# Another order of the stages of a three-block program: weight splits, layer norm rows, preparations, rough scores and the second local block

## The chip, the cores and the metric

The kernel runs on one Trainium2 chip with all 8 cores, each of which executes the same instructions on its own share of the data. The metric is the device time of the slowest core, in microseconds. Before the change it is 1140.07 us, the median of 2 runs (1138.32 to 1141.83).

## What is computed

Input x is 4 sequences x 1024 tokens x 256. Two cores share a sequence, each makes half of its tokens. The whole is a local transformer of depth 2, a causal attention and the same local transformer again:

```python
x = x + 0.5 * _L0_ffn_ref(_layernorm(x), wqkv, q_scale, k_scale, wo, ln_g, ln_b, w1, b1, w2, b2)
x = x + _L0_attn_ref(_layernorm(x), Wq, Wk, Wv, Wo, q_norm_w, k_norm_w)
x = x + 0.5 * _L0_ffn_ref(_layernorm(x), ...same weights...)

# _L0_ffn_ref, for each of 2 layers (8 heads of 64, window 128):
h = shift_token(x)                       # second half of the columns from the token before
q, k, v = split(h @ wqkv)
q = l2norm(q) * qs; k = l2norm(k) * ksc; q, k = rotary_xpos(q, k)
x = x + local_attention(q, k, v) @ wo    # own and previous window, softmax
h = layernorm(shift_token(x)) * lg + lb
a, g = split(h @ w1 + b1)
x = x + (a * gelu(g)) @ w2 + b2

# _L0_attn_ref: 16 heads of 16, rmsnorm of q and k, rope, causal softmax, output through Wo
```

## The kernel before

**Tiles and blocks.** Tokens are tiles of 128. There are three blocks. `ffn1` is a `local_block` of two layers over 8 tiles each; its items are numbered 0 to 15 (8 to 15 are layer 1). `attn` is the `attention_block` over 4 pairs of tiles. `ffn2` is a `local_block` again, with items 0 to 10: tiles 2 to 7 in its first layer, 3 to 7 in its second. The four matrices of a layer are split into a high and a low part, so that a product is three passes (L714, L715, L716).

**Stages.** A block is a list of stages, each with an item. In a local block: X and XN are the statistics and the scale of the first layer norm, RT and RS the load of the rotary tables and their scaling (L1208, L1213 on GpSimd), H the shift and the transpose of a tile, A1 the product with wqkv and what VectorE and GpSimd make of it (L1228, L1236, L1241: add, inverse root, scale), A2 the transposes of q and k, S the rough scores of four pairs of heads with their row maxima on VectorE (L743, L1111), M the maxima, C the transposed scores and probabilities and weights on v, PV the normalised output (L1034), D1 its transpose and D2 the product with wo, E1, EN and E2 the second layer norm (statistics, L1143, transposes), FA and FB the product with w1 and the activation, F2 the product with w2. In attn: L1, L2 and N the layer norm, A1 the products with Wq, Wk, Wv and the rmsnorm, P the parts of q and k (L2105), A2 their transposes, V, M, C, PV as above with R the rough work, D, Y the product with Wo, E1 and E2 the end.

**Weights and what is done once.** WD n is a weight load that SP issues (L623), WS n its split on ScalarE (L917) and then VectorE (L1060). There are 3 slots for staged pieces, so WD n is placed right behind WS n-3. SET is what GpSimd fills once in a block: in the local block qB and kB (L1199, L1200), in attn v and qT (L2060, L2061). ONCE fills qk_parts, W and WO are the splits of attn's weights (L1808, L1809, L1920, L1921 and L1813, L1926).

**Order.** Every engine runs one program that takes steps of the three blocks in turn. The time of an item is its stage's time plus the `turns` entry of its item (pace is 1.000 everywhere), and all engines go through the same sorted list (`build_program`):

```python
for _, _, name in sorted((SCHEDULES[name]["from"] + time * SCHEDULES[name]["pace"], n, name)
                         for name, part in parts.items() for n, (time, _) in enumerate(part.timed)):
    next(programs[name])
```

The times are no times of the chip; they set only the order of the instructions on each engine. An engine does nothing for a stage in which it has no part. A block's program runs from its beginning to its first stage at that stage's turn. For attn on SP these are all the loads of its weights, tables and x:

```python
wait_for_room(sp)
load(0)
for n, name in enumerate(("Wq", "Wk")):
    load_once(w_in, wqk_in[:, :, n * D:(n + 1) * D], w[name].rearrange("(k p) n -> p k n", p=P))
```

They are 13 loads (L1598, L1601). SP also issues the shifts of the tiles by one token (L611, L613), of which H and E1 need one each, and it waits ahead of each for the tile's new x.

Of the kernel before, what the change touches and what calls it, by code (L numbers as in the profile page):

```python
# [2255 lines left out]
```

How the kernel before makes its waits and increments, by code:

```python
    def wait(self, engine, name):  # L86
        if self.has(name):
            engine.wait_ge(self.semaphore, self.value(name))
# [19 lines left out]
    def fill(self, engine, use):  # L108
        bank, turns = self.number[use] % len(self.banks), self.number[use] // len(self.banks)
        if turns:
            engine.wait_ge(self.freed(use), self.free_base[bank] + turns)
        elif self.held:
            engine.wait_ge(*self.held[bank])
        return self.of(use)
# [31 lines left out]
    def wait(self):  # L147
        self.engine.wait_ge(self.semaphore, self.count)
# [47 lines left out]
    def build(self, pool):  # L196
# [8 lines left out]
        chain.step(pool.affine_select(out=self.c["band"][:, :], in_=self.c["band"][:, :], compare_op=ALU.is_ge,  # L205
                                      fill=MASKED, base=P, pattern=[[-1, 2 * P]], channel_multiplier=1))
        chain.wait()
        chain.step(pool.affine_select(out=self.c["band"][:, :], in_=self.c["band"][:, :], compare_op=ALU.is_ge,
                                      fill=MASKED, base=0, pattern=[[1, 2 * P]], channel_multiplier=-1))
        chain.wait()
        pool.tensor_copy(self.c["ident_bf"][:, :], self.c["ident"][:, :])
        pool.tensor_copy(self.c["ident_r"][:, :], self.c["ident"][0:16, 0:16])
        pool.tensor_copy(self.c["band_bf"][:, :], self.c["band"][:, :])
        pool.wait_ge(self.edge_in, 16 * 3)
        pool.tensor_copy(self.c["band_edge_T"][:, :], self.room).then_inc(self.done, 1)
        pool.wait_ge(self.done, 1)
# [1 line left out]
    def wait(self, engine):  # L219
        engine.wait_ge(self.done, 1)
```

## Time and profile before

| | |
|---|---|
| median of 2 runs | 1140.07 us (1138.32 to 1141.83) |
| the profiled execution | 1151.17 us |
| its slowest core (core 1), span | 1149.4 us |
| spans of the other cores | 1131.9 to 1143.2 us |
| busy in that span: TensorE | 910.3 us (79%) |
| VectorE | 652.6 us (57%) |
| ScalarE | 517.0 us (45%) |
| GpSimd | 467.5 us (41%) |
| mean granted TensorE clock of core 1 | 0.860 of 2.4 GHz |

The profiled execution is 11.1 us above the median of the others, and 1.8 us of it lie outside the span. Busy time counts every instruction of an engine. The engines work side by side, so the chain of what ended last tells what a microsecond is worth. In the timelines, a row's bracket holds the idle time of the engine ahead of it and what ended it. Three parts of the span belong to the blocks: ffn1 to about 490 us, attn from about 425 to 790 us, ffn2 from about 765 us to the end.

### The profile page before, as it was taken

Reading aid. Unit: us, or ns where it says so; the run is one execution under the profiler, and the core shown is the slowest. Engines: PE = TensorE matmul, PEld = TensorE weight load, DVE = VectorE, ACT = ScalarE, POOL = GpSimd, SP = SyncE. Lnnn points to the kernel's source line nnn. Section 1 sums busy time; section 2 is a strip of 40 time slices with the busy share of each in tenths; the row PEclk is TensorE's granted clock in tenths of the full one; section 3 lists DMA queues with packets and bytes.
Section 4 is the critical chain, followed back from the end, with each engine's and each line's share of the span. In section 5 each row is a group of like instructions: output and inputs, shape, how many; then the busy total and the mean of one; then the engine's idle time right before and its main releaser. Section 6 shows DMA issues by size and latency. Waiting matters only on the chain.

```text
span 1149.4 us, 17101 instructions; the slowest of 8 cores (1131.9 to 1149.4 us)
## 1 busy us (share of the span) xinstructions
PE 910.3 (79%) x6022; PEld 766.8 (67%) x6022; DVE 652.6 (57%) x1832; ACT 517.0 (45%) x938; POOL 467.5 (41%) x533
## 2 busy tenths in 40 slices
PE   2369998999899895856678998993678877788996
PEld 1257887888797895855555555553557876666885
DVE  3656764655668662446687777014677434557342
ACT  2234454454465543323344766661345533334542
POOL 2775654555555531353221100026565124764121
PEclk9667787799899998787679999997789978978997
DMA  7300001000011002101000004000111110000000
GB/s 159 100 14 9 18 8 40 25 13 8 8 45 41 3 6 48 45 3 40 7 1 1 1 1 100 1 15 9 32 39 44 30 35 17 30 17 27 3 13 19
DMA packets 51236, 30.96 MB, mean 27 GB/s; under 512 B 30681, under 2 KB 46544, under 8 KB 51152
## 3 DMA queue, kind: packets, MB, share of 16 engines
q1 hardware_dynamic: 51152, 29.87, 9.8%
q8 instruction: 49, 0.80, 0.3%
q14 instruction: 35, 0.29, 0.1%
HBM read 25.73 MB, written 0.66 MB: 23 GB/s over the span
## 4 chain that ended last, share of the span: by engine, by line
PE 57%; DVE 15%; POOL 10%; issue 7%; ACT 6%; DMA 4%; SPq 2%; POOLq 0%; DVEq 0%; ACTq 0%
PE ffn_work_ps L714 9%; PE ffn_work_ps L715 8%; PE ffn_work_ps L716 8%; PE ffn_work_ps L722 5%; PE attn_st_ps L1648 4%; PE attn_o_ps L1683 3%; PE ffn_o_ps L782 3%; PE ffn_o_ps L780 3%; PE attn_s_ps L1665 3%; POOL ffn_inv L1236 2%; POOL ffn_qk_twice L1241 2%; PE ffn_st_ps L765 2%; PE ffn_st_ps L767 2%; PE ffn_st_ps L768 2%; POOL ffn_room L1228 2%
## 5 line engine op out<-in xcount | busy, mean ns | idle before, releaser
L1228 POOL TENSOR_TENSOR ffn_room<-ffn_room 128x512 f32<-128x512 f32 x53 | 68.2, 1286 | 141.5 <-DVE ffn_room L1094 141.5
L1265 POOL TENSOR_TENSOR ffn_actT_lo<-ffn_act,ffn_actT_hi 128x256 fp32r<-128x256 f32 (+1 forms) x84 | 57.5, 692 | 144.1 <-ACT ffn_actT_hi L1007 143.5
L714 PE MATMUL ffn_work_ps<-ffn_hnT_hi,ffn_w_hi 128*128 128x256 f32 (+1 forms) x336 | 100.7, 300 | 14.5 <-issue 5.1
L722 PE MATMUL ffn_work_ps<-ident,ffn_qk_twice 128*128 128x128 f32 x424 | 76.1, 348 | 42.7 <-POOL ffn_qk_twice L1241 23.6
L1241 POOL TENSOR_TENSOR ffn_qk_twice<-ffn_room,ffn_inv 128x1024 f32<-128x1024 f32 x53 | 102.2, 1948 | 2.1
L958 ACT ACTIVATE ffn_probs<-ffn_st_ps 128x512 f32<-128x512 f32 (+1 forms) x108 | 59.6, 557 | 95.3 <-PE ffn_st_ps L768 93.9
L2000 DVE CUSTOM_DVE_ANT_0 attn_s_ps<-attn_s_ps,attn_rough_mask 128x512 f32<-128x512 f32 (+3 forms) x160 | 91.2, 629 | 14.3 <-PE attn_s_ps L1665 14.2
L716 PE MATMUL ffn_work_ps<-ffn_hnT_hi,ffn_w_lo 128*128 128x256 f32 (+1 forms) x336 | 98.5, 294 | 0.0
L722 PEld LDWEIGHTS ffn_work_ps<-ident,ffn_qk_twice 128*128 128x128 f32 x424 | 65.7, 182 | 48.9 <-POOL ffn_qk_twice L1241 28.7
L715 PE MATMUL ffn_work_ps<-ffn_hnT_lo,ffn_w_hi 128*128 128x256 f32 (+1 forms) x336 | 98.1, 293 | 0.0
L1159 DVE SCALAR_TENSOR_TENSOR ffn_act<-ffn_work_ps,ffn_b,ffn_act 128x256 f32<-128x256 f32 (+1 forms) x84 | 38.6, 463 | 81.9 <-PE ffn_work_ps L716 45.7
L782 PE MATMUL ffn_o_ps<-ffn_v,ffn_probs 128*128 128x65 f32 x416 | 81.8, 287 | 0.0
L1648 PE MATMUL attn_st_ps<-attn_qT,attn_kT 128*128 128x256 f32 x288 | 77.2, 351 | 5.3 <-ACT attn_probs L1835 4.9
L767 PE MATMUL ffn_st_ps<-ffn_qA,ffn_kA 128*128 128x256 f32 (+1 forms) x216 | 80.6, 375 | 0.0
L743 PE MATMUL ffn_s_ps<-ffn_kA,ffn_qA 128*128 128x256 f32 (+1 forms) x208 | 50.2, 326 | 37.8 <-DVE ffn_top L1111 36.8
L1236 POOL TENSOR_TENSOR ffn_inv<-ffn_inv,minus_half 128x16 f32<-128x16 f32 (+1 forms) x27 | 78.2, 2897 | 2.2
L714 PE MATMUL ffn_work_ps<-ffn_wqkv_hi,ffn_hT_hi 128*128 128x512 f32 x160 | 73.3, 458 | 6.5 <-DVE ffn_hT_lo L1022 3.9
L1111 DVE CUSTOM_DVE_ANT_0 ffn_s_ps<-ffn_s_ps,band 128x256 f32<-128x256 f32 (+1 forms) x176 | 69.0, 433 | 14.5 <-PE ffn_s_ps L743 14.3
L714 PEld LDWEIGHTS ffn_work_ps<-ffn_hnT_hi,ffn_w_hi 128*128 128x128 f32 x336 | 65.0, 193 | 17.6 <-issue 6.7
L780 PE MATMUL ffn_o_ps<-ffn_v,ffn_probs 128*128 128x65 f32 x368 | 74.3, 286 | 0.0
L1648 PEld LDWEIGHTS attn_st_ps<-attn_qT,attn_kT 128*128 128x128 f32 x288 | 53.1, 204 | 29.1 <-ACT attn_probs L1835 16.9
L1835 ACT ACTIVATE attn_probs<-attn_st_ps 128x512 f32<-128x512 f32 x96 | 55.2, 596 | 37.0 <-PE attn_st_ps L1657 24.4
(206 smaller groups left out, 2704.8 us busy)
## 6 DMA issues: line engine op xcount, KB each, us to landing
ffn_staged<-in_L_ffn_wqkv SPq DMA_DIRECT2D x16, 384.0 KB, 4.6
ffn_staged<-in_L_ffn_w SPq DMA_DIRECT2D x16, 341.0 KB, 3.3
ffn_rot<-in_rope_local SPq DMA_DIRECT2D x27, 128.0 KB, 3.6
ffn_x_shift<-x_tile SPq DMA_DIRECT2D x53, 63.5 KB
ffn_staged<-in_L_ffn_wo SPq DMA_DIRECT2D x8, 256.0 KB, 4.4
ffn_staged<-in_L_ffn_w SPq DMA_DIRECT2D x4, 384.0 KB, 3.5
x_tile<-in_L_attn_x SPq DMA_DIRECT2D x8, 128.0 KB, 3.4
ffn_staged<-in_L_ffn_w SPq DMA_DIRECT2D x4, 256.0 KB, 3.8
```

The source lines that it names most:

```text
L714: eng.matmul(out, ahi, bhi, start=(k == 0), stop=False)
L715: eng.matmul(out, ahi, blo, start=False, stop=False)
L716: last = eng.matmul(out, alo, bhi, start=False, stop=(k == len(parts) - 1))
L722: last = eng.transpose(bank[0:src.shape[1], m * P:(m + 1) * P], src, c["ident"][:, :])
L767: eng.matmul(out3, kA[:, h, a, :], queries(qA, h), start=False, stop=False)
L780: eng.matmul(out[:, m, :], probs[:, (j - 1) % 2, h, P:2 * P], v1[:, of_v(j - 1), h, :], start=True, stop=False)
L782: last = eng.matmul(out[:, m, :], probs[:, j % 2, h, 0:P], v1[:, of_v(j), h, :], start=starts(j), stop=True)
L1228: eng.tensor_tensor(by_cos[:, g, :], by_cos[:, g, :], by_sin[:, g, :], ALU.add).then_inc(rope_sem, 1)
L1236: chain.step(eng.tensor_tensor(inv[:, n % 2, mine], inv[:, n % 2, mine], c["minus_half"][:, mine], ALU.pow))
L1241: eng.tensor_tensor(qk_twice[:, g], by_cos[:, g, :].rearrange("p (h a d) -> p h a d", a=1, d=HD) .to_broadcast([P, H, 2, HD]), inv[:, n % ...
L1648: last = eng.matmul(bank[:, m * PT:(m + 1) * PT], kT[:, h // 2, j * P:(j + 1) * P], qT[:, h // 2, h % 2, n % 2, :], start=True, stop=not m ...
L2000: last = eng.tensor_tensor_reduce(keys, keys, mask, 1.0, MASKED, ALU.add, ALU.max, to)
```

## The change

Only the table `SCHEDULES` changes, and so the order of the same instructions on each engine: 45 lines of it, the core of which is:

```diff
     "ffn1": {
-            ("X", -1.136), ("XN", -0.888), ("RT", 0.011), ("H", 0.593), ("RS", 0.796), ("A1", 1.105),
-            ("AN", 1.617), ("A2", 1.956), ("S", 2.307, 0), ("S", 2.498, 1), ("S", 2.583, 2), ("S", 2.839, 3),
-            ("M", 3.007), ("C", 4.335), ("PV", 4.802), ("D1", 5.190), ("D2", 5.538), ("E1", 6.029),
-            ("EN", 6.204), ("E2", 6.720), ("FA", 6.863), ("FB", 6.988), ("F2", 7.310)],
+            ("X", -1.225), ("XN", -0.888), ("RT", 0.006), ("H", 0.593), ("RS", 0.796), ("A1", 1.105),
+            ("AN", 1.617), ("A2", 1.956), ("S", 2.342, 0), ("S", 2.498, 1), ("S", 2.583, 2), ("S", 2.839, 3),
+            ("M", 3.007), ("C", 4.376), ("PV", 4.802), ("D1", 5.195), ("D2", 5.530), ("E1", 6.029),
+            ("EN", 6.275), ("E2", 6.706), ("FA", 6.863), ("FB", 6.988), ("F2", 7.312)],
-            ("qkv", 0.126, 0.435), ("o", 0.684, 5.006), ("1", 1.546, 6.009), ("2", 2.089, 7.829)],
+            ("qkv", 0.126, 0.435), ("o", 0.684, 5.006), ("1", 1.781, 6.009), ("2", 2.654, 7.829)],
-            ("TAIL", -1.500), ("SET", 1.500)],
+            ("TAIL", -1.500), ("SET", 0.778)],
...
     "attn": {
-            ("L1", 0.425), ("L2", 0.996), ("N", 1.573), ("A1", 1.847, 0), ("A1", 2.309, 1), ("P", 2.579),
+            ("L1", 0.403), ("L2", 0.677), ("N", 1.573), ("A1", 1.847, 0), ("A1", 2.309, 1), ("P", 2.579),
...
-            ("PV", 5.050, 3), ("R", 5.121, 2), ("R", 5.313, 3), ("D", 5.539), ("Y", 6.008), ("E1", 6.438),
+            ("PV", 4.987, 3), ("R", 5.189, 2), ("R", 5.313, 3), ("D", 5.540), ("Y", 6.187), ("E1", 6.438),
-            ("ONCE", -0.300), ("W", -0.200), ("SET", 2.600), ("WO", 4.200)],
+            ("ONCE", -1.269), ("W", 0.264), ("SET", 1.822), ("WO", 3.792)],
...
     "ffn2": {
-            ("XN", 1.000), ("RT", -0.250), ("RS", 0.772), ("H", 1.432), ("A1", 1.773), ("AN", 2.211),
+            ("XN", 1.000), ("RT", -0.250), ("RS", 0.772), ("H", 1.513), ("A1", 1.844), ("AN", 2.292),
...
-            ("E2", 7.547), ("FA", 7.685), ("FB", 8.323), ("F2", 9.130)],
+            ("E2", 7.571), ("FA", 7.755), ("FB", 8.316), ("F2", 9.051)],
-            ("qkv", -0.200, 0.000), ("o", 4.542, 3.488), ("1", 5.699, 5.458), ("2", 7.073, 5.759)],
+            ("qkv", -0.200, 0.000), ("o", 5.014, 3.488), ("1", 5.557, 3.854), ("2", 6.900, 6.163)],
...
-            ("TAIL", 5.300), ("SET", 2.950)],
+            ("TAIL", 5.638), ("SET", 3.205)],
```

In ffn2 nearly all stages from H to E1 come 0.07 to 0.08 later, against RS, RT and the weights, which stay or move by themselves.

What that makes of the order, by block. **ffn1, start:** on GpSimd SET moves from behind A1 0 to behind RS 0, ahead of X 2; on ScalarE and VectorE H 1 comes ahead of WS 6 to 9, and on ScalarE A1 1 ahead of WS 10 to 12. **Seam:** attn's program begins on every engine behind D2 12 instead of D2 13, W comes behind E1 13 on GpSimd and VectorE. **attn:** SET ahead of A1 0 0; L2 0 ahead of PV 15; L1 2 ahead of EN 15; WO ahead of A2 1 0; Y 1 behind C 3,0; PV 3 3 ahead of Y 2. **ffn2:** RS 1, 3, 4, 8, 9 and 10 ahead of A1 0, 2, 3, 7, 8 and 9 on GpSimd; WS 4 and 5 behind A1 3, WS 6 to 9 ahead of H 4, WS 10 to 12 ahead of A1 5; WS 19 and 20 ahead of A1 8, WS 21 and 22 behind it, and with them WD 22 to 25 ahead of RT 10 and F2 2. Elsewhere neighbours change places.

## Rows read from the trace of the kernel before

**Rows 1.** The page, section 4: the chain, shares of the span by engine.
```profile
PE 57%; DVE 15%; POOL 10%; issue 7%; ACT 6%; DMA 4%; SPq 2%; POOLq 0%; DVEq 0%; ACTq 0%
```

**Rows 2.** The chain in order of time, 28 to 46 us: start, us, what.
```profile
32.11 2.60 POOL ffn_qB L1199
34.71 2.70 POOL ffn_kB L1200
37.41 5.44 issue
```

**Rows 3.** Timeline of GpSimd, start: start, us, engine, line, op, out<-in, count, [idle <-releaser].
```profile
27.06 0.22 POOL L1191 TENSOR_SCALAR ffn_x_rstd<-ffn_x_mv 128x1 f32<-128x1 f32 x1 [8.36 <-DVE ffn_x_mv L1052]
```

**Rows 4.** Timeline of TensorE, the seam.
```profile
461.14 1.11 PE L722 MATMUL ffn_work_ps<-ident,ffn_o_tok 128*128 128x128 f32 x4 [11.46 <-DVE ffn_o_tok L1034]
462.05 0.31 PE L765 MATMUL ffn_st_ps<-band_bf,ident_bf 128*128 128x128 bf16 x1
...
469.89 0.52 PE L714 MATMUL ffn_work_ps<-ffn_wo_hi,ffn_oT_hi 128*128 128x256 f32 x1
```

**Rows 5.** The chain in order of time, 448 to 476 us.
```profile
451.54 5.53 DMA attn_h_tok<-in_L_attn_Wv
```

**Rows 6.** Busy us by stretch: PE, PEld, DVE, ACT, POOL; PEclk, DMA share, GB/s.
```profile
462.00:475.00 13.00, 12.82 (x74) 12.67 (x72) 4.63 (x14) 4.19 (x9) 4.46 (x11) 0.61 0.28 92
```

**Rows 7.** Timeline of GpSimd, the head of attn.
```profile
496.76 0.73 POOL L2086 TENSOR_TENSOR attn_by_cos<-attn_by_cos,attn_by_sin 128x256 f32<-128x256 f32 x1 [7.12 <-DVE attn_by_sin L1969]
...
507.84 1.81 POOL L2060 MEMSET attn_v<- 128x2048 f32 x1
509.59 6.93 POOL L2061 MEMSET attn_qT<- 128x8192 f32 x1
```

**Rows 8.** Timelines of VectorE, three scales of a tile.
```profile
132.43 1.29 DVE L1143 TENSOR_SCALAR ffn_hn<-x_tile,ffn_mv,ffn_rstd 128x128 f32<-128x128 f32 x1
...
437.62 0.34 DVE L1143 TENSOR_SCALAR ffn_hn<-x_tile,ffn_mv,ffn_rstd 128x128 f32<-128x128 f32 x1
...
494.67 0.73 DVE L1911 TENSOR_SCALAR attn_h_tok<-x_rest,attn_mv_l,attn_rstd_l 128x256 f32<-128x256 f32 x2
```

**Rows 9.** Timelines of GpSimd beside the first two.
```profile
132.28 1.37 POOL L1228 TENSOR_TENSOR ffn_room<-ffn_room 128x512 f32<-128x512 f32 x1 [0.57 <-DVE ffn_room L1094]
...
436.90 0.95 POOL L2052 MEMSET attn_qk_parts<- 128x1024 f32 x1
```

**Rows 10.** Timelines of SP: issues of shifts.
```profile
424.34 1.03 SPq L613 DMA_DIRECT2D ffn_x_shift<-x_tile  x1
...
448.86 1.02 SPq L613 DMA_DIRECT2D ffn_x_shift<-x_tile  x1
...
1008.07 1.03 SPq L613 DMA_DIRECT2D ffn_x_shift<-x_tile  x1
```

**Rows 11.** Timelines of TensorE, five waits elsewhere.
```profile
561.46 1.31 PE L1665 MATMUL attn_s_ps<-attn_kT,attn_qT 128*128 128x384 f32 x2 [1.87 <-DVE attn_top L2000]
...
714.04 0.41 PE L1637 MATMUL attn_work_ps<-ident,attn_o_raw 128*128 128x128 f32 x2 [4.57 <-DVE x_rest L2036]
...
822.62 0.69 PE L722 MATMUL ffn_work_ps<-ident,ffn_qk_twice 128*128 128x128 f32 x2 [2.73 <-POOL ffn_qk_twice L1241]
...
1003.22 0.47 PE L743 MATMUL ffn_s_ps<-ffn_kA,ffn_qA 128*128 128x256 f32 x2 [3.87 <-DVE ffn_top L1111]
...
1012.43 0.47 PE L722 MATMUL ffn_work_ps<-ident,x_tile 128*128 128x128 f32 x1 [0.36 <-DMA ffn_x_shift<-x_tile]
```

**Rows 12.** Timeline of VectorE, the seam.
```profile
458.70 1.23 DVE L1920 TENSOR_TENSOR attn_wqk_lo<-attn_wqk_in,attn_wqk_hi 128x1024 fp32r<-128x1024 f32 x1 [8.83 <-ACT attn_wv_hi L1809]
```

**Rows 13.** Timeline of GpSimd, an RS in ffn2.
```profile
815.85 0.45 POOL L1208 TENSOR_TENSOR ffn_rot<-ffn_rot,ffn_qk_scale 128x128 f32<-128x128 f32 x1
816.26 0.59 POOL L1213 TENSOR_TENSOR ffn_rot<-ffn_rot,ffn_qk_scale 128x64 f32<-128x64 f32 x2
```

**Rows 14.** Timeline of ScalarE, a weight split in ffn2.
```profile
1034.83 0.77 ACT L917 ACTIVATE ffn_w_hi<-ffn_staged 128x682 fp32r<-128x682 f32 x1 [4.17 <-DMA ffn_staged<-in_L_ffn_w]
```

More of the change, by code:

```diff
@@ L1314 @@
         "stages": [
[4 rows of a table removed]
[4 rows of a table added]
         "weights": [
-            ("qkv", 0.126, 0.435), ("o", 0.684, 5.006), ("1", 1.546, 6.009), ("2", 2.089, 7.829)],
+            ("qkv", 0.126, 0.435), ("o", 0.684, 5.006), ("1", 1.781, 6.009), ("2", 2.654, 7.829)],
         "turns": [
-            -0.060, 0.975, 2.049, 2.982, 3.959, 4.959, 5.959, 6.959, 8.143, 9.137, 10.165, 11.165, 12.171,
-            13.171, 14.173, 15.171],
+            -0.044, 0.991, 2.065, 2.972, 3.975, 4.975, 5.975, 6.975, 8.159, 9.153, 10.181, 11.181, 12.187,
+            13.187, 14.184, 15.182],
         "once": [
-            ("TAIL", -1.500), ("SET", 1.500)],
+            ("TAIL", -1.500), ("SET", 0.778)],
     },
@@ L1343 @@
         "stages": [
[4 rows of a table removed]
[4 rows of a table added]
         "weights": [
-            ("qkv", -0.200, 0.000), ("o", 4.542, 3.488), ("1", 5.699, 5.458), ("2", 7.073, 5.759)],
+            ("qkv", -0.200, 0.000), ("o", 5.014, 3.488), ("1", 5.557, 3.854), ("2", 6.900, 6.163)],
         "turns": [
-            1.934, 2.997, 3.985, 5.028, 6.031, 7.028, 11.831, 12.825, 13.861, 14.922, 15.936],
+            1.934, 2.997, 3.985, 5.028, 6.031, 7.028, 11.831, 12.825, 13.861, 14.922, 15.959],
         "once": [
-            ("TAIL", 5.300), ("SET", 2.950)],
+            ("TAIL", 5.638), ("SET", 3.205)],
     },
```

10 rows, old and new, of the table SCHEDULES are left out of this document.

## The prediction

> **What bounds the kernel now.** I read the page's chain first: TensorE holds 57% of it, and the rest is split among VectorE, GpSimd, waits for nothing recorded, ScalarE and DMA [rows 1]. No operation changes, so busy work can't shrink; only waits can. I then listed, stage by stage, the long idle times of TensorE, and for each followed on the other engines what ended it. They lie in four places: the start, the seam between ffn1 and attn, the head of attn, and ffn2. The stretch between (60 to 448 us) has few.
>
> **At the start** the chain passes through GpSimd's two fills, 2.60 and 2.70 us, then 5.44 us with nothing recorded, in which GpSimd computes the norm of q and k of the first tile [rows 2]. The same engine sat idle for 8.36 us before 27.06 [rows 3]: the fills need nothing, they are only queued late.
>
> **At the seam** TensorE is idle for 11.46 us before 461.14, until VectorE normalises the output of tile 14 [rows 4]. VectorE wasn't busy: ahead of that step stands attn's weight split, whose Wv is issued at 451.54 and lands 5.53 us later [rows 5]. After that, TensorE runs 462 to 475 us with 12.82 us busy at a granted clock of 0.61, so mostly at its lower level [rows 6].
>
> **At attn's head** GpSimd fills v and qT for 1.81 and 6.93 us, right ahead of the step P 0 for which ScalarE, VectorE and TensorE wait, though it sat idle for 7.12 us until 496.76 [rows 7].
>
> **The change, part by part.** Only the table of times changes; the merged order of every engine was worked out from both tables, and I name the differences. The sum is made against the profiled execution, 1151.2 us, 11.1 above the median of 1140.1; all differences are carried over to the median unchanged.
>
> A. Start: SET goes ahead of X 2 and A1 0 on GpSimd, right behind RS 0, into the 8.36 us gap [rows 3]. 2.66 + 2.74, some 5.4 us by the chain's 2.60 + 2.70 with their joints [rows 2], leave the path. One danger: VectorE's row-wise scale of tile 1 (TENSOR_SCALAR) would now meet a fill. The rows show one at 1.29 us beside a GpSimd operation of 1.37, where the same line takes 0.34 at 437.62 [rows 8, 9]. If a fill blocks as well, 1.0 us is given back. I take −4.4 (−5.4 to −3).
>
> B. Seam: attn's block now starts behind tile 12's projection on every engine instead of behind tile 13's. SP thus issues its thirteen loads about 24 us earlier, behind the shift of tile 12 (424.34) and not behind that of tile 13 (448.86), and in SP's idle time between the two [rows 10]. Their waits are only for tile 15's q and k and for ffn1's last weight split, both done by then. On VectorE the order becomes PV 14, E1 13, W, D1 14. PV 14 needs only TensorE, so D1 14 starts at about 450.4. C 15 behind it took from 462.05 to 469.89 [rows 4], 7.8 us at the lower level, 3.9 at the upper. What is late next is E1 13 on VectorE: it waits for the shift of tile 13, issued at 448.86. Such a shift issued at 1008.07 let TensorE go at 1012.43, 4.4 us later [rows 10, 11]; so E1 13 starts at 453.2, takes 0.7, W takes 1.8 (1.23 and about half of it for the half as wide part, [rows 12]), the low part of D1 14 takes 0.7: D2 14 at 456.4 for 469.89. That is −13.5. Bounds: all of the idle time and half of the slow stretch, −11.5 − 5, below; −8 if E1 13 waits some microseconds more and the clock stays low.
>
> C. Attn's head: SET goes ahead of A1 0 0 on GpSimd and starts when tile 15's projection is read, near 492. Whatever stood between 507.84 and 516.48 falls away, 8.7 us [rows 7]; A1 0 0's multiplication is late by about 1.5, but VectorE now has L1 2 to do meanwhile, which leaves 0.7. Without contention that is 8.7 − 0.7, −8. But VectorE's scale at 494.67 [rows 8] now lies under the 6.93 us fill. With a GpSimd TENSOR_TENSOR beside it, the same kind took 1.29 for 0.34; with a fill beside it the one case, 437.62 under the fill from 436.90 to 437.85, took 0.34 and ended 0.1 after the fill [rows 8, 9], which is what both blocked and free would give. If a fill blocks it, the chain restarts near 500.8, 6.1 us late, of which L1 2, now ahead of EN 15 on VectorE, fills about 0.7: 8.7 − 6.1 + 0.7 = 3.3. I take the blocked case, −3.3 (−8 to −2), since the one row that decides, 132.43, is blocked.
> The Trainium skill, "SBUF — State Buffer", section "Who interferes with whom", says that GpSimd shares a port pair with VectorE, held for a whole instruction, and that tensor_scalar in a two-port mode takes it while an operation with two SBUF inputs collides only with GpSimd's reads. By that rule fills do block the scale and the sum is the one taken; by the other reading of the row of 0.34 it is 5.7 lower (4.7 here and 1.0 in A).
>
> D. Wo's split stands ahead of A2 1 0 instead of behind it: the 1.87 us idle before 561.46 [rows 11] goes. −1.7 (−2 to 0).
>
> E. Y 1 goes behind C 3,0. TensorE has 4.57 us idle before 714.04 [rows 11], for a weight load of ffn2's, and Y 1 was done inside it; now its 1.5 us falls behind. PV 3 3 before Y 2 gives some back. +1.0 (0 to +2).
>
> F. ffn2, RS on GpSimd ahead of A1 at three early tiles: RS is 0.45 + 0.59 [rows 13], and stands in the chain add, root, scale for which TensorE waits 2.73 us before 822.62 [rows 11]. 3 x 1.04 = −3.1. Weight splits 4 to 12 move, and pieces 7 and 8 load 15 us later: +1.1. Together −2 (−4 to +3).
>
> G. ffn2, splits 19 to 22: before, ScalarE waited 4.17 us for a load at 1034.83 [rows 14], VectorE with it. They are cut in two around A1 8, where TensorE was idle anyhow (3.87 before 1003.22, [rows 11]). Against it: SP now issues pieces 22 to 25 ahead of tile 10's tables and F2 2's shifts, and piece 25 waits for split 22. −3.5 (−6 to +4).
>
> The other swaps of neighbours (some thirty, in ffn1 above all) I cost at nothing: what is moved in TensorE's stream is ready at both places, being covered by a stage or more of slack. Sum: −4.4 − 13.5 − 3.3 − 1.7 + 1.0 − 2 − 3.5 = −27.4. 1151.2 becomes 1123.8, the median 1140.1 becomes 1112.7; I say 1113.
>
> **The rivals.**
> 1. Fills don't block: A −5.4, C −8, all else as above: −33.1, 1107. For it: the scale at 437.62 of 0.34 us; against it: the 1.29 us row [rows 8].
> 2. The starts pay, the rest doesn't: the seam gives 9, since E1 13's shift lands later and the clock stays low through D2 14, and F and G give nothing. −4.4 − 9 − 3.3 − 1.7 = −18.4: 1122. For it: stalls that are taken out of ffn2 often end in the next wait of GpSimd's chain, as 822.62 shows; against it: the idle time of 11.46 has one releaser only.
> 3. The change doesn't do what it says at the seam: a wait ahead of attn's loads isn't met at 424, so that they go out as late as before. Then B is 0 and the rest −13.9: 1126. Against it: SP waits there for things that ended long before.
> 4. Slower: the neighbour swaps in ffn1 aren't free. Twelve pairs of stages change places in TensorE's stream there (D2 with S, A1 with F2, E2 with PV). If the stage now in front waits for VectorE's row maxima as 1003.22 does, 3.87 us, and all do: 12 x 3.87 = 46, net +19: 1159. It decides from 27.4 / 12 = 2.3 us a swap; from 4.2 us a swap, if the lower clock follows each wait as in [rows 6], it is over two per cent. Against it: the shifts in time are 0.01 to 0.09 of a tile.
>
> **How the numbers follow.** Forecast 0.42, rival 1 0.13, rival 2 0.27, rival 3 0.10, rival 4 0.08. The predicted time is the likeliest case's, 1113, its own range 1106 to 1120. The range holding 8 in 10 goes from 1103 (rival 1 with the best bounds) to 1131 (rival 3 and half of the bad ends of F and G, +5 and +7.5); left out are rival 4 and the tails. Two per cent, about what a measurement of this kernel can tell from no change, is 22.8 us: 1117.3. Below it lie rival 1 and four fifths of the forecast, and a little of rival 2: 0.13 + 0.34 + 0.03 = 0.50. Slower by over 2%: 0.05, the part of rival 4 with the clock. Within: 0.45.
>
> **What would show it.** Right: the fills at 18.7 on GpSimd and TensorE's first product of q and k near 38; D1 14 within 1 us of PV 14, and clock 1.0 behind it; P 0 some 4 us nearer to the end of A1 0 1; and the VectorE scale under the qT fill stretched to several microseconds (rival 1: at its 0.37). Wrong: VectorE still idle behind a DMA at the seam; TensorE waits for the shift of F2 2 in ffn2; new waits of 2 us and more in ffn1's stretch.

## The result and the profile after

| | before | after |
|---|---|---|
| median, measured together | 1144.69 us (10 runs) | 1112.66 us (11 runs) |
| ratio | | 0.9694 (0.9656 to 0.9731) |
| the profiled execution | 1151.17 us | 1112.11 us |
| TensorE busy | 910.3 us | 886.7 us |

The medians include executions in which one die was slowed down; the ratio leaves those out. The change makes the kernel 3.1% faster, some 35 us (31 to 39), where 27.4 were forecast. The effect was a quarter larger than forecast. That the median falls on the predicted 1113 is luck: the ratio, applied to the 1140.07 us from which the forecast started, gives 1105.

The page of the changed kernel: the span, the busy times, and the shares of the chain that ended last.

```profile
span 1110.3 us, 17099 instructions; the slowest of 8 cores (1098.5 to 1110.3 us)
...
PE 886.7 (80%) x6022; PEld 748.3 (67%) x6022; DVE 652.1 (59%) x1832; ACT 514.3 (46%) x936; POOL 474.1 (43%) x533
...
PE 56%; DVE 18%; POOL 7%; ACT 7%; DMA 5%; issue 5%; SPq 1%; POOLq 0%; DVEq 0%; ACTq 0%
```

TensorE has the same 6022 products as before, busy for 23.6 us less, and its share of the chain is nearly that of [rows 1]. The same work takes less time at a higher clock: the slowest core shows 0.884, where that of before had 0.860. Four of the eight cores, span and mean granted clock:

```profile
core 2: 1109.9 us, clock 0.881
core 4: 1100.3 us, clock 0.900
core 5: 1098.5 us, clock 0.905
core 7: 1110.3 us, clock 0.884
```

Now the rows that answer to those of before, from core 7, the slowest, unless another is named. The start, on GpSimd and then TensorE, with TensorE's row of before (core 1) ahead of the changed one (timelines; a bracket holds the idle time and what ended it):

```profile
19.09 2.65 POOL L1199 MEMSET ffn_qB<- 128x3072 f32 x1
21.70 2.79 POOL L1200 CAST ffn_kB<-ident 128x3072 fp32r<-128x3072 f32 x1
```

```profile
42.85 1.51 PE L722 MATMUL ffn_work_ps<-ident,ffn_qk_twice 128*128 128x128 f32 x6 [13.27 <-issue]
```

```profile
40.01 1.30 PE L722 MATMUL ffn_work_ps<-ident,ffn_qk_twice 128*128 128x128 f32 x5 [9.09 <-issue]
```

The fills stand where the idle time of [rows 3] was. What took 13.27 us of idle time before 42.85 now takes 9.09, and the product comes at 40.01, where the forecast said near 38.

The seam, VectorE, then TensorE, then the busy times of 13 us (TensorE, weight loads, VectorE, ScalarE, GpSimd, then the clock):

```profile
432.44 0.42 DVE L1034 TENSOR_TENSOR ffn_o_tok<-ffn_o_ps,ffn_rsum 128x256 f32<-128x256 f32 x1
435.63 0.29 DVE L1133 BATCH_NORM_STATS2 ffn_bn<-x_tile 128x6 f32<-128x128 f32 x1 [2.76 <-DMA ffn_x_shift<-x_tile]
...
436.28 1.17 DVE L1920 TENSOR_TENSOR attn_wqk_lo<-attn_wqk_in,attn_wqk_hi 128x1024 fp32r<-128x1024 f32 x1
437.36 0.68 DVE L1921 TENSOR_TENSOR attn_wv_lo<-attn_h_tok,attn_wv_hi 128x512 fp32r<-128x512 f32 x1
```

```profile
432.92 0.65 PE L722 MATMUL ffn_work_ps<-ident,ffn_o_tok 128*128 128x128 f32 x4 [0.73 <-DVE ffn_o_tok L1034]
```

```profile
432.00:445.00 13.00, 11.21 (x97) 10.79 (x97) 9.03 (x25) 6.38 (x13) 6.05 (x11) 1.00 0.03 9
```

PV 14 ends at 432.86 and D1 14 follows 0.1 us later, with 0.73 us of idle time where [rows 4] had 11.46. Behind it VectorE waits 2.76 us for the shift of tile 13, and then come E1 13 and the weight split, as forecast. The stretch that ran at 0.61 in [rows 6] runs at 1.00.

The head of attn, VectorE's scale of a pair, GpSimd's two fills, and TensorE's next product:

```profile
460.39 8.55 DVE L1911 TENSOR_SCALAR attn_h_tok<-x_rest,attn_mv_l,attn_rstd_l 128x256 f32<-128x256 f32 x2
```

```profile
459.97 1.81 POOL L2060 MEMSET attn_v<- 128x2048 f32 x1 [3.68 <-PE ffn_work_ps L716]
461.72 7.07 POOL L2061 MEMSET attn_qT<- 128x8192 f32 x1
```

```profile
469.79 0.55 PE L1629 MATMUL attn_work_ps<-attn_wqk_hi,attn_hT_hi 128*128 128x256 f32 x1 [9.22 <-DVE attn_hT_lo L1945]
```

The pair of scales that took 0.73 us in [rows 8] takes 8.55, and ends 0.15 us after the fill of qT. It takes 8.54 or 8.55 us on every one of the eight cores. TensorE waits 9.22 us for it.

Among the first rough scores of attn stood the 1.87 us of [rows 11]. Before (core 7, with the first of the six products with Wq and Wk behind the scores), then changed (core 5, the same):

```profile
548.30 2.04 PE L1665 MATMUL attn_s_ps<-attn_kT,attn_qT 128*128 128x384 f32 x4 [1.87 <-DVE attn_top L2000]
551.09 0.63 PE L1629 MATMUL attn_work_ps<-attn_wqk_hi,attn_hT_hi 128*128 128x512 f32 x1
```

```profile
522.82 4.08 PE L1665 MATMUL attn_s_ps<-attn_kT,attn_qT 128*128 128x384 f32 x8
526.74 0.39 PE L1629 MATMUL attn_work_ps<-attn_wqk_hi,attn_hT_hi 128*128 128x512 f32 x1
```

The wait is gone, and the products with Wq and Wk behind it, which took 0.63 us each at a granted clock of 0.50, take 0.39 at 1.00. In the middle of attn, in front of C 3,0's first scores, TensorE waits 6.11 us, where [rows 11] had 4.57 in front of 714.04, since Y 1, which was done right ahead of this wait, now comes behind it:

```profile
679.41 0.80 PE L1648 MATMUL attn_st_ps<-attn_qT,attn_kT 128*128 128x256 f32 x2 [6.11 <-ACT attn_qT L1880]
```

### The profile page after: what moved, and what is told of

Read it like the earlier page. It is cut to its first block, busy times and chain, and to the rows that moved or that the text cites. A ratio compares the mean times of both kernels' runs of the same rounds, so it can differ in the third digit from the quotient of the medians.

```text
span 1110.3 us, 17099 instructions; the slowest of 8 cores (1098.5 to 1110.3 us)
## 1 busy us (share of the span) xinstructions
PE 886.7 (80%) x6022; PEld 748.3 (67%) x6022; DVE 652.1 (59%) x1832; ACT 514.3 (46%) x936; POOL 474.1 (43%) x533
## 4 chain that ended last, share of the span: by engine, by line
PE 56%; DVE 18%; POOL 7%; ACT 7%; DMA 5%; issue 5%; SPq 1%; POOLq 0%; DVEq 0%; ACTq 0%
PE ffn_work_ps L714 9%; PE ffn_work_ps L716 8%; PE ffn_work_ps L715 8%; PE ffn_work_ps L722 5%; PE attn_st_ps L1648 4%; PE attn_o_ps L1683 3%; PE ffn_o_ps L782 3%; PE ffn_o_ps L780 3%; PE attn_s_ps L1665 3%; DMA ffn_x_shift<-x_tile 2%; POOL ffn_inv L1236 2%; DMA ffn_staged<-in_L_ffn_wqkv 2%; POOL ffn_qk_twice L1241 2%; DVE ffn_room L1087 2%; DVE ffn_room L1094 2%
## 5 line engine op out<-in xcount | busy, mean ns | idle before, releaser
L722 PE MATMUL ffn_work_ps<-ident,ffn_qk_twice 128*128 128x128 f32 x424 | 72.1, 335 | 33.7 <-POOL ffn_qk_twice L1241 17.5
L722 PEld LDWEIGHTS ffn_work_ps<-ident,ffn_qk_twice 128*128 128x128 f32 x424 | 62.4, 175 | 39.4 <-POOL ffn_qk_twice L1241 22.0
L1648 PE MATMUL attn_st_ps<-attn_qT,attn_kT 128*128 128x256 f32 x288 | 77.3, 353 | 11.5 <-ACT attn_qT L1880 6.1
L782 PE MATMUL ffn_o_ps<-ffn_v,ffn_probs 128*128 128x65 f32 x416 | 81.2, 286 | 0.0
L767 PE MATMUL ffn_st_ps<-ffn_qA,ffn_kA 128*128 128x256 f32 (+1 forms) x216 | 78.0, 363 | 0.0
L1111 DVE CUSTOM_DVE_ANT_0 ffn_s_ps<-ffn_s_ps,band 128x256 f32<-128x256 f32 (+1 forms) x176 | 69.0, 433 | 13.9 <-PE ffn_s_ps L743 13.7
L714 PE MATMUL ffn_work_ps<-ffn_wqkv_hi,ffn_hT_hi 128*128 128x512 f32 x160 | 69.6, 435 | 6.0 <-DVE ffn_hT_lo L1022 4.1
L1835 ACT ACTIVATE attn_probs<-attn_st_ps 128x512 f32<-128x512 f32 x96 | 55.1, 596 | 35.1 <-PE attn_st_ps L1657 23.1
```

The source lines that it names most:

```text
L714: eng.matmul(out, ahi, bhi, start=(k == 0), stop=False)
L722: last = eng.transpose(bank[0:src.shape[1], m * P:(m + 1) * P], src, c["ident"][:, :])
L767: eng.matmul(out3, kA[:, h, a, :], queries(qA, h), start=False, stop=False)
L782: last = eng.matmul(out[:, m, :], probs[:, j % 2, h, 0:P], v1[:, of_v(j), h, :], start=starts(j), stop=True)
L1648: last = eng.matmul(bank[:, m * PT:(m + 1) * PT], kT[:, h // 2, j * P:(j + 1) * P], qT[:, h // 2, h % 2, n % 2, :], start=True, stop=not m ...
```

## How the traces are compared

Each profile has eight cores. As the lead of a kernel at a place I take the start of TensorE's transposes of a stage (H, D1, or those of attn), the median over the eight cores, minus the same in a kernel of reference. The reference is not the profiled execution of before, for the reason that two of its cores show (busy times from 125 to 175 us, core 1 and core 7, same columns as above):

```profile
125.00:175.00 50.00, 47.68 (x311) 43.77 (x310) 34.31 (x90) 24.55 (x47) 29.53 (x32) 0.81 0.04 10
```

```profile
125.00:175.00 50.00, 44.68 (x332) 40.45 (x331) 35.72 (x92) 26.67 (x50) 29.62 (x31) 1.00 0.04 10
```

Lead in us against the ffn2-only kernel (negative is earlier), n of a block as in the stages:

| TensorE reaches (reference, us) | changed | start only | new but old ffn1 | seam only | seam, W first | head only | pieces | Y back |
|---|---|---|---|---|---|---|---|---|
| ffn1 H 5 (115.9) | −3.6 | −3.0 | −4.0 | 0.5 | −0.6 | −0.5 | −3.7 | −3.5 |
| ffn1 D1 13 (423.5) | −8.4 | −2.8 | −4.4 | 0.9 | −1.0 | −0.2 | −8.0 | −7.4 |
| ffn1 D1 15 (472.7) | −22.7 | −2.5 | −15.8 | −10.1 | −15.4 | −0.1 | −22.9 | −22.3 |
| attn pair 2 (529.8) | −23.1 | −2.3 | −15.8 | −9.8 | −15.8 | −1.6 | −28.7 | −22.2 |
| attn pair 3 (565.1) | −26.0 | −2.2 | −19.3 | −10.0 | −16.0 | −1.4 | −31.7 | −25.1 |
| attn D, last (761.5) | −21.8 | −2.2 | −15.4 | −9.6 | −15.5 | −1.2 | −27.7 | −23.6 |
| ffn2 D1 5 (925.7) | −20.2 | 0.8 | −13.6 | −6.9 | −10.8 | 1.5 | −26.0 | −23.5 |
| ffn2 D1 10 (1080.7) | −15.4 | 11.5 | −13.4 | 5.4 | −0.6 | 13.8 | −25.2 | −22.5 |

In the last row of the changed kernel, cores 2, 3, 6 and 7 had met the clock of 0.81 on the way; its cores 0, 4 and 5 show −20.5 to −21.7. Kernels that have had the same order up to a row differ there by up to 1 us (0.9, −1.0 and −0.2 at D1 13). Of the kernels below that are made from the changed one, only the last has an interval clear of the changed one's, 0.9656 to 0.9731, so what a single step is worth is read from the leads.

## Experiments

**The seam alone.**

```diff
-            ("ONCE", -0.300), ("W", -0.200), ("SET", 2.600), ("WO", 4.200)],
+            ("ONCE", -1.269), ("W", 0.264), ("SET", 2.600), ("WO", 4.200)],
```

> The kernel before with only attn's ONCE and W at their new times: the 13 loads of attn go out behind the shift of tile 12, W stands behind E1 13. Theory S (the seam is worth what it was worked out to): VectorE's weight split no longer waits for a DMA, D1 14 follows PV 14 within 1 us, and D1 15 comes 13.5 to 14.5 us earlier against D1 13; 1.0 to 1.3% faster, ratio near 0.988. Theory H (the time is given back at the head of attn, where GpSimd's fills and the chain of VectorE wait): D1 15 comes earlier, but the first products of pair 2 of attn (aN 2) by less than 8 us, ratio above 0.993.

Measured: 1128.34 us, ratio 0.9917 (0.9887 to 0.9946). The lead grows by 11.0 us from D1 13 to D1 15 and stays to the end of attn: nothing is given back at the head. The lead is 3 us less than in the changed kernel (14.3). ScalarE and then TensorE, core 5:

```profile
441.36 0.60 ACT L903 ACTIVATE ffn_oT_hi<-ffn_work_ps 128x512 fp32r<-128x512 f32 x1 [1.87 <-PE ffn_work_ps L722]
441.86 1.05 ACT L1808 ACTIVATE attn_wqk_hi<-attn_wqk_in 128x1024 fp32r<-128x1024 f32 x1
442.81 0.62 ACT L1809 ACTIVATE attn_wv_hi<-attn_h_tok 128x512 fp32r<-128x512 f32 x1
443.32 0.65 ACT L958 ACTIVATE ffn_probs<-ffn_st_ps 128x256 f32<-128x256 f32 x2
```

```profile
443.75 0.29 PE L765 MATMUL ffn_st_ps<-band_bf,ident_bf 128*128 128x128 bf16 x1 [1.31 <-ACT ffn_probs L958]
```

Alone, W's 0.264 falls behind D1 14, whose time is then 19.363 against W's 19.364. ScalarE splits the weights between D1 14's high part and tile 15's probabilities, and TensorE waits 1.31 us for these, and more behind.

**The seam, with W ahead of D1 14.**

```diff
-            ("ONCE", -0.300), ("W", -0.200), ("SET", 2.600), ("WO", 4.200)],
+            ("ONCE", -1.269), ("W", 0.250), ("SET", 2.600), ("WO", 4.200)],
```

> As the seam alone, but W at 0.250 for 0.264, which puts W ahead of D1 14 on ScalarE and VectorE, where the changed kernel has it, instead of behind. Theory: in the seam alone ScalarE splits Wq, Wk and Wv behind D1 14's high part and ahead of tile 15's probabilities, for which TensorE waits, and that is the 3 us by which it fell short of the changed kernel between D1 14 and D1 15. So D1 15 comes 13.5 to 14.5 us earlier instead of 10.5, ratio near 0.988 for 0.9917. Rival (the 3 us come from EN, D1 and D2 of the new ffn1 table): D1 15 as in the seam alone.

Measured: 1125.56 us, ratio 0.9865 (0.9845 to 0.9885); the lead from D1 13 to D1 15 is 14.4. ScalarE, core 5:

```profile
436.77 1.04 ACT L1808 ACTIVATE attn_wqk_hi<-attn_wqk_in 128x1024 fp32r<-128x1024 f32 x1
437.72 0.61 ACT L1809 ACTIVATE attn_wv_hi<-attn_h_tok 128x512 fp32r<-128x512 f32 x1
438.73 0.60 ACT L903 ACTIVATE ffn_oT_hi<-ffn_work_ps 128x512 fp32r<-128x512 f32 x1 [0.40 <-PE ffn_work_ps L722]
```

The split is done before D1 14's output arrives. That is the missing 3 us. The 14.4 here against the changed kernel's 14.3 leaves nothing for the other moves between D1 13 and D1 15.

**The head alone.**

```diff
-            ("ONCE", -0.300), ("W", -0.200), ("SET", 2.600), ("WO", 4.200)],
+            ("ONCE", -0.300), ("W", -0.200), ("SET", 1.822), ("WO", 4.200)],
```

> The kernel before with only attn's SET at its new time, ahead of A1 0 0. Theory B (a fill on GpSimd blocks a scale on VectorE for its whole length): the scale pair of 0.73 us is stretched to over 6 us under the fills, the products behind it come about 7 us later, and P 0 about 3 us earlier in all: 0.2 to 0.4% faster, ratio near 0.997. Theory F (fills block nothing): the pair stays below 1 us, P 0 comes 8 us earlier, ratio 0.993.

Measured: 1139.53 us, ratio 0.9990 (0.9968 to 1.0013), which can't be told from no change. By the leads the step is worth 1.5 us from D1 15 to pair 2 and 1.3 to pair 3, where about 3 were expected. VectorE's pair of scales, then GpSimd's fill of qT:

```profile
486.28 6.60 DVE L1911 TENSOR_SCALAR attn_h_tok<-x_rest,attn_mv_l,attn_rstd_l 128x256 f32<-128x256 f32 x2
```

```profile
485.50 6.92 POOL L2061 MEMSET attn_qT<- 128x8192 f32 x1
```

Theory B holds: the pair starts 0.78 us behind this fill, takes 6.60 us and ends 0.46 behind it. Of its 3 us half come.

**Fills in pieces.** The one fill of qT in the changed kernel is written as 32 of 256 columns (the expectation says 16 of 512).

```diff
-                        eng.memset(qT[:, :, :, :, :].bitcast(F32), 0.0).then_inc(set_once, 1)
+                        for part in range(KQ * 2 * 2):
+                            piece = qT[:, :, :, :, :].rearrange("p q a b t -> p (q a b) t")[:, part, :].bitcast(F32)
+                            last = eng.memset(piece, 0.0)
+                        last.then_inc(set_once, 1)
```

> The changed kernel, with GpSimd's fill of qT written as 16 fills of 512 columns instead of one of 8192 (same zeros). In the changed kernel the scale pair of VectorE took 8.55 us from 460.39 on, until the one fill ended. Theory B (each GpSimd instruction keeps VectorE's scale out for its own length and no longer): the pair comes through after the fill of v and one piece, in under 3.5 us, and the transposes of pair 1 (aN 1) come 4 to 6 us earlier; ratio to before near 0.965, 0.4% under the changed kernel. Theory Q (GpSimd's back-to-back fills keep the ports, or the wait was for something else): the pair still takes 8 us and nothing moves.

Measured: 1100.28 us, ratio 0.9632 (0.9593 to 0.9671). VectorE and GpSimd, core 3 (the view ends at the 25th of the 32 pieces, which take 8.52 us in all):

```profile
462.05 1.93 DVE L1911 TENSOR_SCALAR attn_h_tok<-x_rest,attn_mv_l,attn_rstd_l 128x256 f32<-128x256 f32 x2
```

```profile
461.63 1.80 POOL L2060 MEMSET attn_v<- 128x2048 f32 x1 [3.62 <-PE ffn_work_ps L716]
463.38 6.74 POOL L2063 MEMSET attn_qT<- 128x256 f32 x25
```

The pair is down from 8.55 to 1.93 us, of which the fill of v still holds 1.4, and pair 3's transposes come 5.7 us earlier than in the changed kernel. Each fill keeps the scale out for its own length and no longer; between two short ones VectorE gets in. The pair takes 1.93 or 1.94 us on every core. This shows the cause, since nothing but the length of the single fill differs.
The Trainium skill, "SBUF — State Buffer", section "Who interferes with whom", says that a tensor_scalar in a two-port mode and a GpSimd instruction block each other, for the whole instruction of the one that comes first: the traces agree, for fills too, with 8.55 us under the long fill and 1.93 with the pieces.

**The start alone.**

```diff
-            ("TAIL", -1.500), ("SET", 1.500)],
+            ("TAIL", -1.500), ("SET", 0.778)],
```

> The kernel before with only ffn1's SET at its new time, behind RS 0 on GpSimd. Sum of the steps: TensorE's transposes of q and k of tile 0 come 4 to 5 us earlier, of which ScalarE's order of WS 6 to 9 ahead of H 1 may keep 1; 0.35% faster, ratio near 0.9965, and the lead stays the same through ffn1. Rival C (the lead grows by 9 more between 110 and 400 us, as in the changed kernel, because the earlier start itself changes the granted clock there): ratio 0.988, and the granted clock of 100 to 175 us near 1.0 on most cores instead of 0.81.

Measured: 1142.41 us, ratio 1.0001 (0.9974 to 1.0028). The timing doesn't resolve the step. The leads do: 3.0 us at H 5, the same at D1 13, so rival C falls: the start doesn't set off a growing lead. On the other side, all eight cores showed a clock near 1.00 from 125 to 175 us, as in the ffn2-only and seam kernels on most cores; the 0.81 comes and goes with the execution, not with the order.

**The changed kernel with the ffn1 table of before**, except SET.

```diff
-            ("X", -1.225), ("XN", -0.888), ("RT", 0.006), ("H", 0.593), ("RS", 0.796), ("A1", 1.105),
...
-            ("qkv", 0.126, 0.435), ("o", 0.684, 5.006), ("1", 1.781, 6.009), ("2", 2.654, 7.829)],
+            ("X", -1.136), ("XN", -0.888), ("RT", 0.011), ("H", 0.593), ("RS", 0.796), ("A1", 1.105),
...
+            ("qkv", 0.126, 0.435), ("o", 0.684, 5.006), ("1", 1.546, 6.009), ("2", 2.089, 7.829)],
```

> The changed kernel with the ffn1 part of the table before, but for SET, which stays at 0.778. Predicted: the other moves in ffn1 are worth nothing, ratio equal to that of the changed kernel (0.969). Rival, from comparing cores whose granted clock is 1.00 between 125 and 175 us in both: they are worth 5 to 6 us, 2 of it before tile 5's shift, and the rest where the waits of 1.71 us before 309.33 and 1.67 us before 380.55 are gone; ratio near 0.974.

Measured: 1113.82 us, ratio 0.9749 (0.9715 to 0.9784). At H 5 it leads by as much as the changed kernel, at D1 13 by 4.0 less. So the other moves in ffn1, forecast at nothing, are worth 4 us between 116 and 424 us. From D1 13 to D1 15 it leads by 11.4, as the seam alone, and for the same reason: with the old table D1 14 again stands ahead of W.

**ffn2 alone.** The kernel before with the ffn2 part of the new table.

```diff
-            ("XN", 1.000), ("RT", -0.250), ("RS", 0.772), ("H", 1.432), ("A1", 1.773), ("AN", 2.211),
...
-            ("qkv", -0.200, 0.000), ("o", 4.542, 3.488), ("1", 5.699, 5.458), ("2", 7.073, 5.759)],
+            ("XN", 1.000), ("RT", -0.250), ("RS", 0.772), ("H", 1.513), ("A1", 1.844), ("AN", 2.292),
...
+            ("qkv", -0.200, 0.000), ("o", 5.014, 3.488), ("1", 5.557, 3.854), ("2", 6.900, 6.163)],
```

> The kernel before with the whole ffn2 part of the new table. Sum of the steps: 5.5 to 6.5 us, 1.5 to 2 before tile 16's output and 4 to 5 behind, ratio near 0.995. Rival: these gains hang on the other changes, since an order is tuned for one timing of the blocks ahead; alone it is worth less than 2 us, ratio above 0.998.

Measured: 1125.25 us, ratio 0.9865 (0.9847 to 0.9884), nearly three times the sum of the steps. Read against the head-only kernel, which has the old ffn2: 1.2 + 1.5 = 2.7 us up to ffn2 D1 5 (F), and 12.3 more up to D1 10 (G). The places, on core 5. The head-only kernel (S 7's product, then the first and the last of F2 2's 36 products), then the ffn2-only kernel (the same in its order; the granted clock while F2 2 runs is 0.53 in the first and 1.00 in the second):

```profile
990.03 0.77 PE L743 MATMUL ffn_s_ps<-ffn_kA,ffn_qA 128*128 128x256 f32 x2 [3.87 <-DVE ffn_top L1111]
990.59 0.41 PE L714 MATMUL ffn_work_ps<-ffn_w_hi,ffn_actT_hi 128*128 128x256 f32 x1
...
998.77 0.27 PE L716 MATMUL ffn_work_ps<-ffn_w_hi,ffn_actT_lo 43*128 43x256 f32 x1
```

```profile
981.84 0.28 PE L714 MATMUL ffn_work_ps<-ffn_w_hi,ffn_actT_hi 128*128 128x256 f32 x1
...
986.54 0.28 PE L716 MATMUL ffn_work_ps<-ffn_w_hi,ffn_actT_lo 43*128 43x256 f32 x1
988.53 0.47 PE L743 MATMUL ffn_s_ps<-ffn_kA,ffn_qA 128*128 128x256 f32 x2 [1.71 <-DVE ffn_top L1111]
```

F2 2 went ahead of S 7 1 by 0.01 in time. Before, TensorE waited 3.87 us for row maxima and then made F2 2 at its lower level, 8.5 us for 36 products. Now F2 2 comes first, at the upper level, in 5.0 us, and only 1.71 of the wait are left. The second place, from S 8's scores to behind A2 9, the same 55 products (busy times as above), head only and ffn2 only:

```profile
1015.00:1033.60 18.60, 13.14 (x55) 10.14 (x55) 16.08 (x28) 9.37 (x16) 8.12 (x6) 0.72 0.21 57
```

```profile
1010.80:1022.60 11.80, 9.09 (x55) 7.53 (x55) 7.84 (x21) 5.87 (x11) 6.11 (x6) 1.00 0.01 1
```

18.6 us against 11.8: with the splits 19 to 22 gone, VectorE is busy for 7.84 us instead of 16.08, TensorE's waits of about 4 us go, and its work takes 9.09 us at 1.00 instead of 13.14 at 0.72. The two places add up to G: 5.6 and 6.8 us, 12.4 in all, of which 4.9 are idle time and 7.5 the same products at the higher clock.

**The splits alone.**

```diff
-            ("qkv", -0.200, 0.000), ("o", 4.542, 3.488), ("1", 5.699, 5.458), ("2", 7.073, 5.759)],
+            ("qkv", -0.200, 0.000), ("o", 4.542, 3.488), ("1", 5.699, 3.854), ("2", 7.073, 5.759)],
```

> The kernel before with one number changed: the second-layer time of ffn2's w1 splits, 5.458 to 3.854, so that splits 19 to 22 stand ahead of S 7 0 on VectorE and M 6 on ScalarE, and loads 22 to 25 ahead of tile 10's tables and F2 2's shifts on SP. Theory G (the splits stood in VectorE's way before A2 10, cost 4 us of waits there, and the waits put TensorE on its lower level for another 3 to 4 us): 6 to 9 us faster, ratio near 0.9935, and the stretch from S 9's second product to the scores of tile 9 falls from 18.6 to about 12 us at a granted clock near 1.0. Rival W (split 22 waits for its load with S 7 0 and F2 2's shift behind it): TensorE waits 3 to 6 us more before S 7 0 or H 9, and less than 3 us are left, ratio above 0.997.

Measured: 1145.80 us, ratio 1.0026 (1.0006 to 1.0045): a shade slower. TensorE and ScalarE, core 5:

```profile
995.38 0.77 PE L743 MATMUL ffn_s_ps<-ffn_kA,ffn_qA 128*128 128x256 f32 x2 [9.38 <-DVE ffn_top L1111]
```

```profile
992.78 0.77 ACT L917 ACTIVATE ffn_w_hi<-ffn_staged 128x682 fp32r<-128x682 f32 x1 [4.51 <-DMA ffn_staged<-in_L_ffn_w]
```

Rival W is true here: split 22 waits 4.51 us for its load, S 7's maxima stand behind it, and the wait of 3.87 has become 9.38. What is won behind is lost in front: against the head-only kernel it loses 4.4 us more from H 8 to H 9 and wins 3.4 back up to D1 6.

**The changed kernel with these splits back.**

```diff
-            ("qkv", -0.200, 0.000), ("o", 5.014, 3.488), ("1", 5.557, 3.854), ("2", 6.900, 6.163)],
+            ("qkv", -0.200, 0.000), ("o", 5.014, 3.488), ("1", 5.557, 5.458), ("2", 6.900, 6.163)],
```

> The changed kernel with splits 19 to 22 of ffn2 back at 5.458, so that they stand behind M 9 again and loads 22 to 25 behind F2 2's shifts; all else as changed. Moved alone into the kernel before, these splits brought a wait of 9.38 us before S 9 where 3.87 had been, and the net was nothing. Theory G (in the changed kernel they are worth 6 to 8 us, since 19 and 20 go ahead of A1 8 there and 22's load is early): ratio 0.976, and the lower clock and the waits of 1.91, 0.57, 0.73 and 0.84 us before A2 10 are back. Rival (the late gain of ffn2 comes from F2 2, FB 2 and RS, not from the splits): under 2 us lost, ratio below 0.971.

Measured: 1108.15 us, ratio 0.9718 (0.9698 to 0.9738). From ffn2 D1 5 to D1 10 the lead falls from −21.9 to −18.3, 3.6 us; neither 6 to 8 nor under 2. The wait is back in another place, in front of a score of S 8 (core 5):

```profile
993.85 0.76 PE L743 MATMUL ffn_s_ps<-ffn_kA,ffn_qA 128*128 128x256 f32 x2 [6.04 <-DVE ffn_top L1111]
```

In the changed kernel splits 19 and 20 go ahead of A1 8, so that load 22 is out early, and F2 2 fills what is left of the wait. This is argued from the orders; the two weren't tried apart. The same move is worth nothing alone and 3.6 us here.

**The changed kernel with F2 of ffn2 back.**

```diff
-            ("E2", 7.571), ("FA", 7.755), ("FB", 8.316), ("F2", 9.051)],
+            ("E2", 7.571), ("FA", 7.755), ("FB", 8.316), ("F2", 9.130)],
```

> The changed kernel with F2 of ffn2 back at 9.130, so that TensorE does F2 2 (36 products with w2) behind S 7 1 again; F2 0 and F2 3 change places with one neighbour each too. Theory: in the head-only kernel TensorE waited 3.87 us for VectorE's row maxima before S 7 1's second product and then ran F2 2 at its lower level, 990.59 to 998.97; with F2 2 ahead of S 7 1 (ffn2-only kernel) it ran from 981.84 to 986.7 at the upper level and filled most of the wait. So this one place is worth 5 to 6 us: the wait of 3.87 is back, F2 2 takes 8.4 us for 4.9, ratio near 0.974. Rival (the late gain is spread over the other moves): under 2 us lost, ratio below 0.971.

Measured on a chip on which the kernel before took 1165.85 us, 2% above all others; the ratio of 0.9623 (0.9547 to 0.9700) has too wide an interval to place it. The trace of this kernel holds the answer by itself: from H 8 to H 9 of ffn2 each of its eight cores falls back, by 3.7 to 5.3 us (median 4.7); in the changed kernel that lead stays within 0.1. TensorE, core 0:

```profile
968.17 0.76 PE L743 MATMUL ffn_s_ps<-ffn_kA,ffn_qA 128*128 128x256 f32 x2 [6.22 <-DVE ffn_top L1111]
```

In this stretch TensorE's and VectorE's order differs in one pair of stages alone, F2 2 and S 7 1, 0.013 apart in the table, and the pair carries well over a third of G. With the 3.6 us of the splits, some 4 of G's 12 have no experiment of their own.

**The changed kernel with Y back.**

```diff
-            ("PV", 4.987, 3), ("R", 5.189, 2), ("R", 5.313, 3), ("D", 5.540), ("Y", 6.187), ("E1", 6.438),
+            ("PV", 4.987, 3), ("R", 5.189, 2), ("R", 5.313, 3), ("D", 5.540), ("Y", 6.008), ("E1", 6.438),
```

> The changed kernel with attn's Y back at 6.008, so that Y 1 stands ahead of C 3,0 again. Predicted loss of that edit: 1.0 us; the traces of the two kernels show 3 to 4 us lost between the outputs of pairs 1 and 2 (the wait of TensorE before 679.41 is 6.11 us for 4.57 before). If Y 1 is what is late, TensorE's wait falls below 5 us and 2 to 4 us come back, ratio near 0.966. If the other moves there (PV and R of pair 2) are the cause, nothing changes.

Measured: 1100.11 us, ratio 0.9636 (0.9599 to 0.9672). The edit moves Y 1, and also Y 2 back ahead of PV 3 3. At attn's last D it leads the changed kernel by 1.9 us, at ffn2 D1 5 by 3.3. TensorE, core 5:

```profile
679.37 1.01 PE L1648 MATMUL attn_st_ps<-attn_qT,attn_kT 128*128 128x256 f32 x3 [4.78 <-ACT attn_qT L1880]
```

The wait of 6.11 is 4.78. Y's move is the one part of the change found to cost; from pair 3 to the last D 1.5 us are still lost without it, of the changed kernel's 4.2, and their cause is open.

**Both repairs together**: qT in pieces, v in 8 fills (one for each tile), Y at 6.008.

```diff
-                        eng.memset(v1[:, :, :, HD:VW], 1.0)
+                        for t in range(NT):
+                            eng.memset(v1[:, t, :, HD:VW], 1.0)
```

> The changed kernel with both repairs: qT filled in 16 pieces and v in 8 (one per tile), and Y back at 6.008. If they add: 6 us from the pieces, 1 more since the fill of v no longer holds the scale for 1.8 us, 2 to 3 from Y: 9 to 10 us under the changed kernel, ratio to before 0.961 (0.957 to 0.965). If they don't add (the next wait takes it): 0.964, as each alone.

Measured: 1096.11 us, ratio 0.9603 (0.9585 to 0.9621), the fastest kernel here and clear of the changed one's 0.9656 to 0.9731. VectorE's pair of scales, core 5:

```profile
463.96 0.94 DVE L1911 TENSOR_SCALAR attn_h_tok<-x_rest,attn_mv_l,attn_rstd_l 128x256 f32<-128x256 f32 x2
```

By the leads it ends 2.7 us ahead of the pieces alone, so that Y's repair adds nearly in full. The shorter fills of v bring the pair from 1.93 down to 0.94 us, but TensorE's lead shows nothing of it.

## Why the prediction was right, and where it missed

Terms of the sum, in us, against the leads of the changed kernel:

| step | forecast | measured | from |
|---|---|---|---|
| A start | −4.4 | −3 to −4 | start only, changed |
| swaps in ffn1 | 0 | −4.0 | changed against old ffn1 |
| B seam | −13.5 | −14.3 | D1 13 to D1 15 |
| C head | −3.3 | −0.4 | D1 15 to pair 2; head only −1.5 |
| D Wo | −1.7 | −2.9 | pair 2 to pair 3 |
| E Y 1 | +1.0 | +4.2 | pair 3 to the last D; 2.7 of it Y's |
| F, G ffn2 | −5.5 | −12 to −13 | ffn2 only (13.7 to 15.0), less 2 in the changed kernel |
| sum | −27.4 | −32 to −34 | ratio: −35 |

B was right in mechanism and size: the releaser was the DMA of Wv, what was late next was E1 13's shift (landing worked out at 4.4 us behind its issue, measured 4.2: issued at 431.42, seen by VectorE at 435.63), and the clock came back. It didn't see that the tie between W and D1 14 decides 3 us of it. C was right in its choice: the fills block VectorE's scale, which took 8.55 us, and rival 1 falls with it; free of the block the place is worth 5.7 us more, as the pieces show, and 4.7 were stated. A was within 1.4 us.

Five terms were mis-sized. C gave 0.4 us, and 1.5 alone, where 3.3 were forecast and 2 was the least stated: the pair met the fill of v as well, so that it ends 7.8 us late for the 6.1 counted; where the rest goes is open. D gave 2.9 for 1.7: the wait of 1.87 was right, but the products behind it take 0.39 us each instead of 0.63 as well. No kernel moves Wo alone, but between pairs 2 and 3 the leads of all four kernels of the table with Wo at its new place grow by 2.9 to 3.5, and those of the four with the old place change by 0.2 at most. Of G, the cut of splits 19 to 22 in two around A1 8 had the right wait but was costed by its idle time alone: 3.5 us. The runs show 11 to 12 for the whole of it: each wait taken away also takes away the stretch at the lower level behind it (F2 2 in 5.0 us instead of 8.5, 9.09 us busy instead of 13.14), and the largest single piece, F2 2 ahead of S 7 1, was among the swaps costed at nothing. "The other swaps of neighbours (some thirty, in ffn1 above all) I cost at nothing" is the step that failed most plainly: they gave 4.0 us in ffn1 and nearly 5 in ffn2. E said +1.0 from Y 1's own 1.5 us; it cost 2 to 3, and the half of attn behind it 4.2. So the sum is better than its terms: C and E fell short by 6 us together, and the swaps and ffn2 gave 10 to 12 more than was counted. Rival 1's time, 1107, is the nearest to the 1105 that the ratio gives, with a mechanism that the traces refute: a time alone would have picked the wrong one. Rival 2 (ffn2 gives nothing), rival 3 (loads as late as before) and rival 4 (swaps cost) all fall; rival 2's doubt, that a split moved by itself turns into the next wait, was true of the splits alone. Two of the forecast's sums are off by 1 us: rival 2 leaves out E's +1.0 (17.4 us, 1123), and rival 3 with half of 5 and of 7.5 gives 1132, not 1131.

## What to carry to other kernels

Where an engine with a clock that falls when it waits is the bound, price a wait as its idle time plus the difference that the work behind it takes at the lower clock; in G the idle time was 4.9 us of 12.4, at attn's first rough scores 1.9 of 2.9. Look at the swaps of independent work with a stage that waits for another engine, however small they look: the one that fills a wait was worth 4.7 us here, more than the start or the head. A long fill on GpSimd is not free next to VectorE: cut it into short ones where a scale may meet it (32 pieces took GpSimd 8.52 us, the one fill 7.07).
